# A vision tower on one core: the patch stage's embedding, statistics and normalised rows taken tile by tile

**Trace summary.** How to read it: one execution, slowest core, us unless ns; L and a number is a source line. 1 busy time by engine, 2 the same in 40 slices (tenths; PEclk the granted TensorE clock), 3 DMA queues, 4 the chain that set the end, 5 groups by cost and what they waited for, 6 DMA issues and landing times.

```text
span 295.4 us, 5594 instructions
## 1 busy us (share of the span) xinstructions
PE 256.9 (87%) x2199; PEld 209.9 (71%) x2199; DVE 201.0 (68%) x485; ACT 99.9 (34%) x234; POOL 50.4 (17%) x107
## 2 busy tenths in 40 slices
PE   5979969895999999999999799988788999655896
PEld 4768849795978577787777687766656776445684
DVE  2562996298353497878979757866878558978811
ACT  1661141224316611111112564672304427453000
POOL 8560002025212000000000144992000000000000
PEclk9999998857799999999999999999799999957589
DMA  6959450000002600000000000000000000000011
GB/s 195 268 137 281 127 173 6 2 2 1 2 4 91 229 2 0 0 0 2 0 1 0 2 0 2 3 0 2 2 3 0 0 0 2 0 0 1 0 36 47
DMA packets 14471, 12.01 MB, mean 41 GB/s; under 512 B 2995, under 2 KB 13902, under 8 KB 14446
## 3 DMA queue, kind: packets, MB, share of 16 engines
q1 hardware_dynamic: 14376, 11.62, 13.3%
q10 hardware_dynamic: 70, 0.05, 0.1%
HBM read 11.05 MB, written 0.61 MB: 39 GB/s over the span
## 4 chain that ended last, share of the span: by engine, by line
PE 67%; DVE 18%; ACT 7%; issue 3%; DMA 3%; SPq 1%; POOL 0%; ACTq 0%; DVEq 0%
PE bank L1749 48%; PE bank L2259 5%; PE bank L1920 3%; DMA big<-in_x 3%; PE bank L1953 3%; DVE part L1588 2%; PE bank L1984 2%; PE bank L1805 2%; DVE big L1652 1%; DVE keys_n L1633 1%; PE bank L1895 1%; ACT big L731 1%; DVE big L1686 1%; ACT xT L780 1%; ACT big L1006 1%
## 5 line engine op out<-in xcount | busy, mean ns | idle before, releaser
L1749 PE MATMUL bank<-xT,big 128*128 128x296 f32 (+1 forms) x192 | 45.7, 391 | 0.0
L1749 PEld LDWEIGHTS bank<-xT,big 128*128 128x128 f32 x192 | 34.3, 190 | 9.5 <-issue 0.2
L1749 PE MATMUL bank<-xT,fT 128*128 128x296 f32 (+12 forms) x96 | 24.6, 416 | 0.6 <-DVE xT L1609 0.6
L857 ACT ACTIVATE cen<-bank 128x296 f32<-128x296 f32 x20 | 8.3, 418 | 46.4 <-PE bank L1749 40.7
L1749 PE MATMUL bank<-big,cur 128*128 128x256 f32 (+1 forms) x100 | 23.3, 381 | 0.7 <-DVE cur L1363 0.7
L1744 PE MATMUL bank<-ident,ones 128*128 128x128 f32 x104 | 18.8, 352 | 5.3 <-POOL rsd L556 3.5
L1749 PEld LDWEIGHTS bank<-xT,fT 128*128 128x128 f32 x96 | 17.2, 191 | 7.1 <-issue 2.1
L1744 PEld LDWEIGHTS bank<-ident,ones 128*128 128x128 f32 x104 | 17.7, 261 | 5.7 <-POOL rsd L556 3.5
L1749 PEld LDWEIGHTS bank<-big,cur 128*128 128x128 f32 (+1 forms) x100 | 18.0, 182 | 4.9 <-DVE cur L1363 1.5
L1376 DVE SCALAR_TENSOR_TENSOR h<-bank,route,h 128x256 f32<-128x256 f32 (+1 forms) x40 | 17.0, 477 | 2.9 <-PE bank L1749 2.9
L662 POOL TENSOR_SCALAR big<-keys_n,k_w 128x256 f32<-128x256 f32 x24 | 17.4, 746 | 4.8 <-DVE keys_n L1467 4.8
(11 more groups left out here) (324 smaller groups left out, 513.8 us busy)
## 6 DMA issues: line engine op xcount, KB each, us to landing
big<-in_x SPq DMA_DIRECT2D x3, 576.0 KB, 8.0
big<-in_L_ffn_w_gate SPq DMA_DIRECT2D x2, 512.0 KB, 6.9
big<-in_L_ffn_w_up SPq DMA_DIRECT2D x2, 512.0 KB, 6.9
big<-in_L_ffn_w_down SPq DMA_DIRECT2D x1, 1024.0 KB, 5.6
small<-in_L_tok_lin_w SPq DMA_DIRECT2D x3, 256.0 KB, 5.4
small<-in_L_ffn_w_gate SPq DMA_DIRECT2D x1, 768.0 KB, 5.0
small<-in_L_ffn_w_up SPq DMA_DIRECT2D x1, 768.0 KB, 6.9
small<-in_L_ffn_w_down SPq DMA_DIRECT2D x1, 768.0 KB, 8.2
```

The source lines that it names most:

```text
L857: empty(act.activation(silu[:, c, :], b[:, 0:HP], ACT.Silu))
L1749: ins = pe.matmul(out_, a_, b_, start=(n == 0), stop=(n == len(pairs) - 1))
```

**Timings so far.**

| what | value |
|---|---|
| median of 3 runs | 297.14 us (295.61 to 297.22) |
| profiled execution, its own time | 297.15 us |
| its span in the profile | 295.4 us |
| busy PE / DVE / ACT / Pool | 256.9 / 201.0 / 99.9 / 50.4 us |
| chain that ended last, by engine | PE 67%, DVE 18%, ACT 7%, issue 3%, DMA 3% |
| granted clock, 0 to 42.2 us | 1.00 |
| granted clock, 42.2 to 55 us and 55 to 75 us | 0.87 and 0.64 |

**Task.**

```python
def _L0_tok_ref(x, ln1_w, ln1_b, lin_w, lin_b, ln2_w, ln2_b, pos_embedding, cls_token):
    patches = x.reshape(B, C, h, P, w, P).transpose(0, 2, 4, 3, 5, 1)
    patches = patches.reshape(B, h * w, P * P * C)
    y = _layernorm(patches, ln1_w, ln1_b)
    y = jnp.einsum('bnp,pd->bnd', y, lin_w) + lin_b
    y = _layernorm(y, ln2_w, ln2_b)
    cls = jnp.broadcast_to(cls_token, (B, 1, y.shape[-1]))
    y = jnp.concatenate([cls, y], axis=1)
    return y + pos_embedding[:, :n + 1]
```

**Change tried.** Pool copies all six window columns of a channel, and ACT none. DVE takes the statistics of the third channel before it centres the weights. PE turns the first half of channel 1 ahead of the mean row, makes no chunk of the embedding ahead of the third channel, and makes the five tiles one after another, each in a bank of its own. DVE takes one tile at a time through its steps, interleaved with the next tile's; ACT makes one root for each tile and step, in the order `ROOTS`; Pool makes the normalised rows `xn` of tiles 0 to 3 and DVE those of tile 4. The small matrices are emptied after the rows, not within the layer norm's wait for its root.

```diff
@@ order of the fills of PSUM's banks @@
     channel(0)
     f.append((("cs",), "act"))
+    channel(1, (0,))
     f.append((("mr",), "act"))
     f.append((("cr",), "dve"))
-    channel(1)
+    channel(1, (1,))
     channel(2)
-    f.extend((("y", t), "dve") for t in range(2))
     f.append((("rt",), "rates"))
-    f.extend((("y", t), "dve") for t in (2, 4))
+    f.extend((("y", t), "dve") for t in range(TT))
     f.append((("wl",), "dve"))
...
+ROOTS = ["image", *(("embedded", t) for t in range(2))]
+for _t in range(2, TT):
+    ROOTS.extend((("placed", _t - 2), ("embedded", _t)))
+ROOTS.extend(("placed", _t) for _t in range(TT - 2, TT))
+ROOT = {key: n + 1 for n, key in enumerate(ROOTS)}
@@ Pool @@
             for c in range(NC):
                 pool.wait_ge(images_in[c], 16)
-                for w in range(POOL_WINDOWS):
+                for w in range(NG):
                     pool.tensor_copy(patches[c][:, w, :].rearrange("p (line q) -> p line q", q=PS), pv[:, c, :, w, :]).then_inc(windows_pool, 1)
...
             pool.memset(qT[:, 4 * R:QROWS], 0.0).then_inc(attn_cleared, 1)
+            for t in range(TT - 1):
+                pool.wait_ge(rstd_ready, ROOT["placed", t])
+                pool.tensor_scalar(xn[:, t, :], h[:, t, :], mv[:, t, 0:1], rstd[:, t:t + 1],
+                                   ALU.subtract, ALU.mult).then_inc(xn_by_pool, 1)
@@ ScalarE @@
-            windows(0)
             channel(0)
             b = take(act, ("cs",))
             empty(act.copy(col_sums, b[:, 0:D]))
+            channel(1, (0,))
             b = take(act, ("mr",))
             empty(act.mul(mean_row, b[:, 0:D], 1.0 / PV))
-            for c in (1, 2):
-                windows(c)
-                channel(c)
+            channel(1, (1,))
             act.wait_ge(consts_ready, N_CONSTS)
             inverse_root(96, slice(0, NG))
+            channel(2)
...
-            for j in range(3):
-                root_of_tiles(j)
+            for of, t in ROOTS[1:-1]:
+                inverse_root(LAST if (of, t) == ("embedded", TT - 1) else P, slice(t, t + 1))
             b = take(act, ("bq",))
             empty(act.copy(bqh[:, :], b[:, 0:2 * NH]))
             attn_weight("q0")
...
-            inverse_root(P, slice(0, TT))
+            inverse_root(P, slice(TT - 1, TT))
             act.wait_ge(cols_in, 16 * N_COLS)
             turned(0)
@@ VectorE @@
             channel_statistics(1)
-            emptied(dve, ("mr",))
-            for k in range(2):
-                centred_weights(k)
             link(channel_statistics(2))
...
-            def rest_of_weights():
-                for k in range(2, POOL_CHUNKS[0]):
+            def weights_and_row():
+                emptied(dve, ("mr",))
+                for k in range(POOL_CHUNKS[0]):
                     centred_weights(k)
...
-            variance_given(ins, rest_of_weights)
+            variance_given(ins, weights_and_row)
...
             link(dve.tensor_reduce(rtok, of_group, AX.X, ALU.add))
+            spread_small_weights()
...
-            variance_given(embedded(0), spread_small_weights)
-            placed(0)
-            embedded(1).then_inc(var_ready, 1)
-            embedded(2).then_inc(var_ready, 1)
-            dve.wait_ge(rstd_ready, 3)
-            placed(1)
-            dve.wait_ge(rstd_ready, 4)
-            stats = placed(2)
-            roots[0] = 4
-            layer_norm(2, stats, small_matrices)
+            def embedded(t):
+
+                n = rows_of(t)
+                b = take(dve, ("y", t))
+                ins = dve.scalar_tensor_tensor(out=h[0:n, t, :], in0=b[0:n, 0:D], scalar=rtok[0:n, t:t + 1],
+                                               in1=c_row[0:n, :], op0=ALU.mult, op1=ALU.add)
+                empty(ins)
+
+            def embedded_statistics(t):
+                emptied(dve, ("y", t))
+                return mark(dve.bn_stats(st[0:rows_of(t), TT + t, :], h[0:rows_of(t), t, :]))
+
+            def embedded_variance(t, given):
+                after(given)
+                n = rows_of(t)
+                dve.bn_aggr(mv[0:n, t, :], st[0:n, TT + t, :]).then_inc(var_ready, 1)
+                roots[0] += 1
+
+            def normed(t):
+
+                n = rows_of(t)
+                dve.wait_ge(rstd_ready, ROOT["embedded", t])
+                dve.scalar_tensor_tensor(out=h[0:n, t, :], in0=h[0:n, t, :], scalar=mv[0:n, t, 0:1],
+                                         in1=r_ln2w[0:n, :], op0=ALU.subtract, op1=ALU.mult)
+                return mark(dve.tensor_tensor(masked[0:n, t:t + 1], rstd[0:n, t:t + 1], addend[0:n, t, D:D + 1], ALU.mult))
+
+            def placed(t, given):
+
+                n = rows_of(t)
+                after(given)
+                return mark(dve.scalar_tensor_tensor(out=h[0:n, t, :], in0=h[0:n, t, :], scalar=masked[0:n, t:t + 1],
+                                                     in1=addend[0:n, t, 0:D], op0=ALU.mult, op1=ALU.add))
+
+            def placed_statistics(t, given):
+                after(given)
+                return mark(dve.bn_stats(st[:, t, :], h[:, t, :]))
+
+            def placed_variance(t, given):
+                after(given)
+                dve.bn_aggr(mv[:, t, :], st[:, t, :]).then_inc(var_ready, 1)
+                roots[0] += 1
+
+            embedded(0)
+            embedded_variance(0, embedded_statistics(0))
+            for t in range(1, TT):
+                embedded(t)
+                of_norm = normed(t - 1)
+                of_tile = embedded_statistics(t)
+                of_place = placed(t - 1, of_norm)
+                embedded_variance(t, of_tile)
+                of_stats = placed_statistics(t - 1, of_place)
+                if t < TT - 1:
+                    placed_variance(t - 1, of_stats)
+            of_norm = normed(TT - 1)
+            placed_variance(TT - 2, of_stats)
+            of_place = placed(TT - 1, of_norm)
+            of_stats = placed_statistics(TT - 1, of_place)
+            placed_variance(TT - 1, of_stats)
+            dve.wait_ge(xn_by_pool, TT - 1)
+            dve.wait_ge(rstd_ready, ROOT["placed", TT - 1])
+            dve.tensor_scalar(xn[:, TT - 1, :], h[:, TT - 1, :], mv[:, TT - 1, 0:1], rstd[:, TT - 1:TT],
+                              ALU.subtract, ALU.mult).then_inc(xn_ready, TT)
+            small_matrices()
@@ TensorE @@
-            def channel(c):
-                for g in range(2):
-                    pe.wait_ge(windows_pool, POOL_WINDOWS * c + (POOL_WINDOWS if g else 3))
-                    if g:
-                        pe.wait_ge(windows_act, c + 1)
+            def channel(c, gs=range(2)):
+                for g in gs:
+                    pe.wait_ge(windows_pool, NG * c + 3 * (g + 1))
...
-            pe.wait_ge(image_of_ready, 1)
-            embedding_of_first(CHUNK_ORDER[:2])
             channel(2)
-            for t in range(2):
-                fill(("y", t))
-            embedding_of_first(CHUNK_ORDER[2:])
...
             b = fill(("rt",))
+            pe.wait_ge(image_of_ready, 1)
             pe.wait_ge(rstd_ready, 1)
             for t in range(TT):
                 ins = product(b[:, t * NG:(t + 1) * NG], [(image_of[:, t * P:(t + 1) * P], rstd[0:96, 0:NG])])
             full(ins)
-            embedding((2, 3))
-            embedding((4,))
+            for t in range(TT):
+                b = fill(("y", t))
+                rows = P if t < TT - 1 else LAST
+                for k in range(PK):
+                    if t == 0:
+                        ...
+                    ins = pe.matmul(b[0:rows, 0:D], patT[:, k, t * P:t * P + rows], lin_w[:, k, :], start=(k == 0), stop=(k == PK - 1))
+                full(ins)
             small_matrices()
...
                     for t in range(2 * j, min(2 * j + 2, TT)):
-                        pe.wait_ge(xn_ready, (ready - 1) * TT + t + 1)
+                        if n == 0 and t < TT - 1:
+                            pe.wait_ge(xn_by_pool, t + 1)
+                        else:
+                            pe.wait_ge(xn_ready, (ready - 1) * TT + t + 1)
```

More of the change, by code:

```diff
@@ L84 @@
 DA = D + 1 + NG
-POOL_WINDOWS = 4
-CHUNK_ORDER = (0, 1, 4, 5, 2, 3)
 POOL_CHUNKS = (4, 5)
@@ L93, in fills @@
 def fills():
-    def channel(c):
-        f.extend((("xp", 2 * c + half, g), "act") for g in range(2) for half in range(2))
+    def channel(c, gs=range(2)):
+        f.extend((("xp", 2 * c + half, g), "act") for g in gs for half in range(2))
     f = [(("ln",), "act")]
@@ L408, in build @@
         windows_pool = sem("windows_pool")
-        windows_act = sem("windows_act")
         pads_cleared = sem("pads_cleared")
@@ L422, in build @@
         xn_ready = sem("xn_ready")
+        xn_by_pool = sem("xn_by_pool")
         exp_done = sem("exp_done")
@@ L591, in _ @@
             emptied(pool, ("mr",))
-            pool.wait_ge(windows_pool, NC * POOL_WINDOWS)
+            pool.wait_ge(windows_pool, NC * NG)
             for k in POOL_CHUNKS:
@@ L713, in inverse_root, with channel @@
```

(24 more changed lines are left out.)

**Forecast.** The bound was the path from the last images through TensorE's embedding to the first normalised rows. The embedding ending earlier gave 2.0 us and the part behind it 0.2, together 2.2: 294.9 us, range 292.3 to 297.3.

**Outcome.** The edit saved 1.5% of the run time.

The kernel after the change took 292.25 us (median of 4 runs, 292.10 to 292.73) beside 297.14 us before (295.61 to 297.22); the ratio is 0.985, with a 95% interval from 0.982 to 0.988. Repeated later, with more runs of both (12 and 17), it was 292.70 us beside 296.65 us, ratio 0.988 (0.984 to 0.992). Ratios and their intervals leave out slow executions, those more than 1.5% above the fastest of the same kernel, so a ratio need not be the quotient of the two medians given. So the change saves 3.6 us (0.0121 of 296.65) to 4.9 us (297.14 less 292.25), where the prediction's sum was 2.2.

The account below looks back on a forecast made before the run.

Parts of the forecast that it names:

- the prediction's sum: Whole kernel: 2.0 us from the embedding ending earlier plus 0.2 us behind it, 2.2 us saved; faster had chance 0.64.
- The prediction's mechanism: Patch stage: without ACT's three window copies and with statistics ahead of the mean row, the embedding ends 2.0 us earlier.
- the root at 18.9: Images' statistics: root ready at 18.9 us, from mean row about 16.9, two column copies 1.15, root 0.5 and hand-overs.
- the rates' end at 20.1: TensorE ahead of the embedding: the rates follow the images' root to 20.1 us, then all 60 matmuls start.
- The embedding's length: TensorE's embedding: all 60 matmuls in one stretch after the rates, 13.3 us, ending at 33.4 instead of 35.4 us.
- The end of the stage: Last tile to first projection: 9.3 us before; projection at about 42.5 us after, a gain of only 0.2 us.
- The waits that the prediction named: Behind the last tile: ACT's weight copies delay the last root to about 39.6 us; small matrices delay the second transposes' bank.
- the 5 us that were estimated: DVE behind the embedding: only the last tile's chain is left there, about 5 us.
- a lower time, near 293 us: Whole kernel: ends near 293 us if the wait for banks behind the last rows does not bind.
- The other side: Pool's rows slow DVE and TensorE's idling lowers its clock through 9 us of projections: about 299 us; slower had chance 0.11.

**Why the prediction had the right direction and too small a size.**

The prediction gave 294.9 us, a saving of 2.2; the chip gave 292.25 beside 297.14 at first (ratio 0.985, interval 0.982 to 0.988) and 292.70 beside 296.65 when repeated (0.988, 0.984 to 0.992). That is the low end of its range, 292.3 to 297.3.

**The main cause of the gain is the patch stage: it hands its rows to the first projection 2.9 us earlier on the mean of the profiles.** The first projection began at 44.75 and 44.29 us in two profiles of the kernel before, and at 42.62, 40.70, 40.68 and 42.44 in four profiles with the changed patch stage (two of them with filler matmuls much later in the program): means of 44.52 and 41.61. Of these 2.9 us, 1.8 are a last tile that is done earlier and 1.1 a shorter end of the stage.

*Why it can begin earlier.* The prediction's mechanism holds. The third channel's statistics no longer stand behind the mean row, and ACT copies no window columns; the root of the images' statistics was ready at 18.26 us in place of 23.55 (the line below is that of before), and the rates' product began at 18.40 in place of 26.39.

```profile
23.34 0.21 ACT L713 ACTIVATE rstd<-var 96x6 f32<-96x6 f32 x1
```

The prediction put the root at 18.9 and the rates' end at 20.1; the embedding began at 19.55 and, in the repeat, at 18.89. This term was too cautious by 0.5 to 1.2 us.

*The embedding's length was mis-sized in two of four profiles, and against the saving.* The prediction took 13.3 us for 60 matmuls, from the rows of before. The first profile of after had 14.90, the repeat of the same code 13.20; the two profiles with fillers, which stand far behind this stage, had 13.22 and 14.90. In the first, PE's granted clock fell in the embedding; the windows show it:

```profile
20.00:22.00 2.00, 2.00 (x7) 1.62 (x6) 1.70 (x3) 0.40 (x1) 1.67 (x3) 0.53 1.10 375
22.00:24.00 2.00, 2.00 (x7) 1.59 (x7) 0.00 (x0) 0.00 (x0) 0.00 (x0) 0.62 0.93 278
```

and in the repeat, over the same stretch, it did not:

```profile
20.00:22.00 2.00, 2.00 (x11) 1.74 (x11) 2.00 (x3) 0.00 (x0) 2.00 (x3) 1.00 1.08 376
22.00:24.00 2.00, 2.00 (x11) 1.77 (x10) 0.85 (x5) 0.50 (x2) 0.15 (x2) 1.00 0.82 235
```

(Columns: stretch in us, length, busy us and instructions of PE, PEld, DVE, ACT and Pool, granted clock, DMA share, GB/s.) In the windows with a mean clock of 0.53 and 0.62, mostly at the lower of its two levels (1.2 of 2.4 GHz), PE made 7 matmuls in 2 us, at 1.00 it made 11. With the clock up the last tile is done at 32.09 us, 2.4 to 3.4 earlier than before; with the clock down the embedding gives 1.7 us of that back. Ahead of this stretch PE did the same in both executions: patch transposes, a few short products and a wait of 0.5 us. In three profiles with the old order of the embedding (one with fillers behind it) its last stretch, 52 matmuls and the rates' product, took 12.58 us each time, at full clock. So the new order may lay the embedding open to the fall, but so few profiles don't settle it.

*The end of the stage was sized 9.1 us and took 8.17 and 8.61*, against 9.31 and 9.82 before. The waits that the prediction named are there: ACT makes its weight copies between the last two roots, so DVE waits 1.18 us for the last one, and the second bank of transposes begins only when the small matrices have left their bank. But the four copies took 1.15 us together and not 1.4, and part of them ran ahead of the last variance, so they held the root back by only 0.5 to 0.6 us. And the last tile's own chain is shorter than the 5 us that were estimated: its last variance stood 4.1 us behind the tile. So this part gave 1.1 us, on the mean of all the profiles, where the prediction gave it 0.2.

*The sum, and what was luck in it.* On the mean of the four profiles with the changed stage the embedding began at 19.1 us where the prediction had 20.1, took 14.1 us where it had 13.3, and the end of the stage took 8.4 where it had 9.1: the first projection at 41.6 and not at 42.5. So the mis-sized terms are the embedding's begin (1.0 us too late), its length (0.8 too short) and the end of the stage (0.7 too long). That the last tile came at 33.2 us on the mean, beside a forecast of 33.4, is partly luck, since two errors cancelled. The rest of the miss, 1.3 to 1.8 us by the medians, lies behind the stage, where the prediction let nothing change. The prediction also named a lower time, near 293 us, if the wait for the small matrices' bank did not bind. That time nearly came, but not for that reason: PE idled for this bank in both profiles, 0.18 us in the first and 1.03 in the repeat.

*What lies behind the stage differs as much without the change.* Of the first pair's 5.0 us of span, 2.9 arose behind the projection's begin, in code that is the same. Second profiles of both kernels, with no change of code, show where it comes from:

| from the first projection to the end | before | before, again | after | after, again |
|---|---|---|---|---|
| length | 250.65 us | 247.11 us | 247.78 us | 250.60 us |
| busy PE | 221.2 us | 216.2 us | 217.1 us | 220.9 us |
| busy DVE / ACT | 174.2 / 82.4 us | 174.0 / 82.4 us | 174.2 / 82.5 us | 173.9 / 82.4 us |
| granted clock | 0.91 | 0.93 | 0.93 | 0.91 |

PE makes the same matmuls in all four; its busy time and the length go with the granted clock and not with the code, and DVE and ACT take the same time throughout. In the first pair the difference counts for the change, in the second against it, and by the second pair alone, spans of 291.4 and 291.3 us, the change would seem to do nothing. But that second profile of before is an unusually short execution: it took 293.14 us, where the 17 runs beside it had a median of 296.65 and only one was faster. The down products of the last stage show it in the small: 16.02 and 14.72 us before, 14.69 and 15.86 after, by the granted clock. Shifting that stage by fillers in the expert stage, with the changed patch stage as it is, gave 15.46 and 15.96 us: the change did not make it shorter.

The Trainium skill, in "TensorE: Matmul & The Clock Gate", section "What's actually happening", says that the gate's timing does not start anew with a kernel, so that the same kernel meets it in different places from run to run. The two lengths of one embedding, 13.20 and 14.90 us, agree with that. For modelling, the same section of the Trainium skill puts the cost of the clock's ramp below 1% of a typical kernel's span. Here the part behind the stage alone differed by 3.5 us of a span of 295, which is 1.2%, between two profiles of the kernel before, with 5.0 us more of PE's busy time on the same matmuls; for this kernel the measurement decides.

*The other side did not come.* The prediction's way to a slower kernel was that Pool's rows slow DVE and that idling lowers the clock. DVE's operations kept their lengths (0.46 to 0.48 us for a tile's norm, 0.43 for its statistics, as before). The clock did fall behind the last tile, to 0.79 and 0.72, but so it did before (0.94 and 0.69), and the end of the stage was shorter after the change all the same. The projections had a granted clock of 1.00 and 0.90 after and of 0.89 and 0.96 before.

What stays open: the runs side by side give 3.6 to 4.9 us, the mean of the profiled begins 2.9. The difference, 0.7 to 2.0 us, may come from the few profiles that there are, or from a clock that stays up a little more often after the change; six profiles can't tell these apart. Whether the early chunks that the change gives up would have kept the clock up is open too: made again, they went with a full clock in the one profile taken, but the changed stage without them had that in two profiles of four. How the gain divides between the parts of the change was read from the traces, not tried part by part.

**What to carry to other kernels.**

Compare two kernels at the point where the changed code hands over, and take several profiles of each: the part behind it, in which nothing was changed, differed by 3.5 us from one execution to the next, as much as the whole gain. A forecast for a long matmul stretch needs two lengths, one at either level of the clock, where the traces show that the clock falls near it. When a stage is split into tiles, look at what else stands in the queue of the engine that makes the last tile's small step: here VectorE waited 1.2 us for a last root, and about half of that was four weight copies that stood ahead of it.

**What the runs showed of the hardware.**

Pool's normalised rows (`xn`, one tile of 128x256 elements at a time) were dearer than its other operations of that size: subtracting a mean and multiplying by a root took 1.22 to 1.55 us, where scaling the weights on the same engine took 0.65 to 0.69, and DVE makes a tile's rows in 0.41. The profile's spans on Pool are rough, but the repeat of the same code had the same 1.22 to 1.55. The first line is DVE's, the second Pool's own weights, the third Pool's rows (timeline of after):

```profile
39.78 0.41 DVE L1214 TENSOR_SCALAR xn<-h,mv,rstd 128x256 f32<-128x256 f32 x1 [1.18 <-ACT rstd L720]
...
16.72 0.69 POOL L598 TENSOR_SCALAR small<-small,cur 128x256 f32<-128x256 f32 x1 [1.72 <-ACT cur L740]
...
29.75 1.46 POOL L605 TENSOR_SCALAR xn<-h,mv,rstd 128x256 f32<-128x256 f32 x1 [8.08 <-ACT rstd L720]
```

It cost nothing here, since Pool's last tile of rows, from 38.16 to 39.38 us, was ready ahead of the root at 39.64 for which DVE's rows of the last tile waited. DVE also waits for Pool's rows there, so with the root more than 0.3 us earlier they would be the next thing to end last.
